# Decoder layer on eight cores: opening loads, diagonal blocks, key projection and late weight splits rearranged

### What does this kernel compute?

```python
def _L0_attn_ref(x, Wq, Wk, Wv, Wo, Wdown, Wup):     # 16 heads of 32, rank 32
    q, k, v = heads(x @ Wq.T), heads(x @ Wk.T), heads(x @ Wv.T)
    q_r = jnp.einsum('bhtd,dr->bhtr', q, Wdown)       # the same for k_r and v_r
    scores = jnp.einsum('bhqr,bhkr->bhqk', q_r, k_r) / np.sqrt(r)
    y_r = jnp.einsum('bhqk,bhkr->bhqr', softmax(scores), v_r)
    y = jnp.einsum('bhtr,rd->bhtd', y_r, Wup)
    return y.transpose(0, 2, 1, 3).reshape(B, T, D) @ Wo.T

x = x + _L0_attn_ref(_layernorm(x), ...)              # x: (16, 112, 512)
x = x + _L0_xattn_ref(_layernorm(x), ctx, mask, ...)  # ctx: (16, 375, 512)
x = x + _L0_ffn_ref(_layernorm(x), W1, W2, W3)        # (fwht(silu(x @ W1.T) * (x @ W3.T))) @ W2.T
```

### What was edited?

- The two 32 x 32 matrices are loaded once each into a tile `blocks`, and GpSimd copies them to the eight places on the diagonals; TensorE's fold waits for these copies (`blocks_done`) and not for loads.
- ScalarE runs a one-element Exp at the start. Its order is then x of row 0, first query weight chunk, x of row 1; VectorE takes the lower part of x of row 0 ahead of that of the first weight chunk.
- The loads of query weight chunks 1 to 3 wait for x (chunk 1 for row 0, chunks 2 and 3 for row 1), and each later load of the opening waits for a landing one turn later in the list.
- The key projection goes over input channels 0 and 1 for all outputs, then (behind the fold of the queries) over channels 2 and 3, where it went over all channels for output tiles 0 and 1 and then 2 and 3. ScalarE's copy of the first keys moves behind the value weight's second upper part.
- In the feed-forward part the lower parts of the second half of g1 and of g2 move to later steps (one at step 9, two at 11, one at 12; before two at 9 and two at 11).

```diff
--- before.py
+++ after.py
@@ -61,7 +61,7 @@
 LATE_HI = {2: (("f5", 0),), 3: (("f5", 1),), 4: (("f6", 0),), 5: (("f6", 1),), 6: (("f7", 0), ("f7", 1)), 7: (("g0", 0),), 8: (("g0", 1),),
            9: (("g1", 0), ("g1", 1)), 10: (("g2", 0),), 11: (("g2", 1),), 12: (("g3", 0),), 13: (("g3", 1),)}
 LATE_LO = {2: (("f5", 0),), 3: (("f5", 1),), 4: (("f6", 0),), 5: (("f6", 1),), 6: (("f7", 0), ("f7", 1)), 7: (("g0", 0),), 8: (("g0", 1),),
-           9: (("g1", 0), ("g1", 1)), 11: (("g2", 0), ("g2", 1))}
+           9: (("g1", 0),), 11: (("g1", 1), ("g2", 0)), 12: (("g2", 1),)}
 
 ROW_PARTS = ("wo",)
 
@@ -92,7 +92,7 @@
     return [part[index] for part in pair]
 
 
-SEMS = ("zeroed padded ones_done consts_done ident_in diag_in had_in small_in wide_in bo_in "
+SEMS = ("zeroed padded ones_done consts_done ident_in diag_in blocks_done had_in small_in wide_in bo_in "
         "stats_done aggr_done veps_done rstd_done xn_done xt_ready x32_done wq_hi wq_lo xt_hi_done xt_lo_done "
         "folds_ready folds_done split_hi split_lo "
         "k_ready ks_done q_ready qraw_done qf_ready qs_done v_ready v_done "
@@ -148,6 +148,7 @@
         yst, ymv, ysc = sb("yst", [T, NB, 6]), sb("ymv", [T, NB, 2]), sb("ysc", [T, NB, 2])
         mx = sb("mx", [T, 2, KC])
         total, rtotal = sb("total", [T, 2, KC]), sb("rtotal", [T, 2, KC])
+        blocks = sb("blocks", [DH, 2, DH])
         fence, fence_act = sb("fence", [1, 1]), sb("fence_act", [1, 1])
         stage = sb("stage", [P, 13888])
 
@@ -224,9 +225,11 @@
             for j in range(NB):
                 sp.dma_start(x[:, j], dram["x"][:, j]).then_inc(x_in[j], 16)
             for c in range(KC):
+                if c:
+                    sp.wait_ge(x_in[c // 2], 16)
                 sp.dma_start(raw[0][:, c * D:(c + 1) * D], dram["wq"][:, c * D:(c + 1) * D]).then_inc(wq_in[c], 16)
             turns = [(name, half) for name in ("wk", "wv", "ctx0", "xk") for half in range(2)]
-            landed = x_in + [wq_in[0], wq_in[1], wq_in[3]] + [arrived[turn] for turn in turns]
+            landed = [x_in[1], wq_in[0], wq_in[1], wq_in[3]] + [arrived[turn] for turn in turns]
             for n, (name, half) in enumerate(turns):
                 sp.wait_ge(landed[n], 16)
                 load(name, (half,))
@@ -290,6 +293,15 @@
             pool.wait_ge(s["consts_done"], 2)
             for j in range(NB):
                 inverse_deviation(0, j)
+            pool.wait_ge(s["diag_in"], 32)
+            pool.wait_ge(s["zeroed"], 2)
+            pool.wait_ge(s["rstd_done"], NB)
+            for g in range(HQ):
+                r = slice(DH * g, DH * g + DH)
+                for n, dst in enumerate((down_bd, up_bd)):
+                    if g or n:
+                        pool.wait_ge(s["blocks_done"], 2 * g + n)
+                    pool.tensor_copy(dst[r, r], blocks[:, n]).then_inc(s["blocks_done"], 1)
             for u in range(UNITS):
                 normalise(u)
             pool.wait_ge(s["wide_in"], 48)
@@ -321,24 +333,24 @@
                     last = pe.transpose(out[:, c * T:(c + 1) * T], xn[:, j, c * P:(c + 1) * P], ident[0:T, 0:T])
                 last.then_inc(s["xt_ready"], 1)
 
-            def project(name, mts, out, ready):
+            def project(name, out, ready, cs=range(KC)):
 
                 w = [part[:].rearrange("p (c d) -> p c d", c=KC) for part in slots[0 if name == "wq" else SLOT[name]]]
-                for c in range(KC):
+                for c in cs:
                     if name == "wq":
                         pe.wait_ge(s["wq_lo"], c + 1)
-                    elif mts[0] == 0 and c % 2 == 0:
+                    elif c % 2 == 0:
                         split_ready(name, c // 2)
                     for low in range(2):
                         if name == "wq" and c == 0:
                             pe.wait_ge(s["xt_lo_done" if low else "xt_hi_done"], NB)
-                        for o, mt in enumerate(mts):
-                            at, m = out[o // 2][:, o % 2 * PT:(o % 2 + 1) * PT], slice(mt * P, (mt + 1) * P)
-                            first, done = c == 0 and low == 0 and o % 2 == 0, c == KC - 1 and low == 1
+                        for mt in range(KC):
+                            at, m = out[mt // 2][:, mt % 2 * PT:(mt % 2 + 1) * PT], slice(mt * P, (mt + 1) * P)
+                            first, done = c == 0 and low == 0 and mt % 2 == 0, c == KC - 1 and low == 1
                             last = pe.matmul(at, w[0][:, c, m], xt[low][:, c], start=first, stop=done, skip_group_check=True)
                             if not low:
                                 pe.matmul(at, w[1][:, c, m], xt[0][:, c], start=False, stop=False, skip_group_check=True)
-                            if done and o % 2:
+                            if done and mt % 2:
                                 last.then_inc(s[ready], 1)
 
             def cross_query(j, out):
@@ -497,17 +509,17 @@
             for j in range(NB):
                 transpose_x(0, j, bank[6 + j])
                 multiply_ones(WARM[1 + j])
-            project("wq", (0, 1, 2, 3), (bank[2], bank[3]), "q_ready")
-            pe.wait_ge(s["diag_in"], 16 * 2 * HQ)
+            project("wq", (bank[2], bank[3]), "q_ready")
+            pe.wait_ge(s["blocks_done"], 2 * HQ)
             pe.matmul(bank[5][:, 0:P], down_bd, down_bd, start=True, stop=True)
             pe.matmul(bank[5][:, P:2 * P], down_bd, up_bd, start=True, stop=True).then_inc(s["folds_ready"], 1)
-            project("wk", (0, 1), (bank[0],), "k_ready")
+            project("wk", (bank[0], bank[1]), "k_ready", range(2))
             pe.wait_ge(s["folds_done"], 2)
             for half in range(2):
                 pe.wait_ge(s["qraw_done"], half + 1)
                 pe.matmul(bank[6 + half][:, 0:2 * PT], fold_q[:], qraw[:, 2 * half:2 * half + 2].rearrange("p c n -> p (c n)"),
                           start=True, stop=True).then_inc(s["qf_ready"], 1)
-            project("wk", (2, 3), (bank[1],), "k_ready")
+            project("wk", (bank[0], bank[1]), "k_ready", range(2, KC))
             split_ready("wv")
             rows("wv", 0, bank[4][0:T, :]).then_inc(s["v_ready"], 1)
             pe.wait_ge(s["ks_done"], 2)
@@ -735,13 +747,14 @@
                     act.activation(hid[0][:, part[0], part[1]], fly[1][:, part[0], part[1]], ACT.Copy).then_inc(s["hid_hi_done"], 1)
 
             act.dma_start(ident[:], dram["ident"]).then_inc(s["ident_in"], 16)
-            act.wait_ge(s["zeroed"], 2)
-            for g in range(HQ):
-                r = slice(DH * g, DH * g + DH)
-                act.dma_start(down_bd[r, r], dram["wdown_t"]).then_inc(s["diag_in"], 16)
-                act.dma_start(up_bd[r, r], dram["wup"]).then_inc(s["diag_in"], 16)
+            for n, name in enumerate(("wdown_t", "wup")):
+                act.dma_start(blocks[:, n], dram[name]).then_inc(s["diag_in"], 16)
+
+
+            act.wait_ge(s["ones_done"], 1)
+            act.activation(fence_act[:], ones[0:1, 0:1], ACT.Exp)
+            own_x_hi(0)
             query_weight_hi(0)
-            own_x_hi(0)
             own_x_hi(1)
             query_weight_hi(1)
             query_weight_hi(2)
@@ -751,10 +764,10 @@
             raw_queries(0)
             raw_queries(1)
             split_hi("wv", 0)
-            own_keys(0)
             own_queries(0)
             own_queries(1)
             split_hi("wv", 1)
+            own_keys(0)
             own_keys(1)
             split_hi("ctx0", 0)
             split_hi("ctx0", 1)
@@ -1009,8 +1022,8 @@
                 statistics(0, j)
             for j in range(NB):
                 apply(0, j)
+            own_x_lo(0)
             query_weight_lo(0)
-            own_x_lo(0)
             own_x_lo(1)
             query_weight_lo(1)
             query_weight_lo(2)
```

### What does the profiler show before the change?

The page is one execution under the profiler, slowest core; times in us unless marked ns, Lnnn a source line. Parts: engine busy times, 40 slices in busy tenths (PEclk is TensorE's granted clock), DMA queues, the critical chain, the costliest instruction groups (busy, mean ns, idle before and its releaser), DMA issues.

```text
span 195.9 us, 3599 instructions; the slowest of 8 cores (193.8 to 195.9 us)
## 1 busy us (share of the span) xinstructions
PE 188.5 (96%) x1434; PEld 150.5 (77%) x1434; DVE 139.5 (71%) x258; ACT 99.0 (51%) x183; POOL 23.3 (12%) x40
## 2 busy tenths in 40 slices
PE   8689999999999999999999999999999899999994
PEld 8589877988777788778777677777777677777773
DVE  1393358999975744979497798888787888798202
ACT  0465555876682742565464653457667474714000
POOL 1300000561156000610002100300000000000000
PEclk9979999999999999999999999999999999999999
DMA  4999889999405000870469000500799000000101
GB/s 133 228 253 311 232 188 222 308 299 255 142 12 207 3 0 0 201 231 3 134 207 294 14 0 3 214 2 0 236 289 324 13 0 0 0 3 0 47 0 47
DMA packets 9891, 24.76 MB, mean 126 GB/s; under 512 B 1943, under 2 KB 3447, under 8 KB 9876
## 3 DMA queue, kind: packets, MB, share of 16 engines
q1 hardware_dynamic: 9348, 24.45, 42.6%
q10 hardware_dynamic: 528, 0.10, 0.3%
HBM read 24.08 MB, written 0.46 MB: 125 GB/s over the span
## 4 chain that ended last, share of the span: by engine, by line
PE 86%; DVE 5%; ACTq 3%; ACT 3%; issue 1%; POOL 0%; DVEq 0%; POOLq 0%
PE bank L86 20%; PE bank L88 19%; PE bank L87 19%; PE bank L350 4%; PE bank L338 3%; PE bank L433 3%; PE bank L421 3%; PE bank L477 3%; PE bank L437 3%; PE bank L392 2%; DVE slot_lo L854 2%; ACTq L741 2%; PE bank L340 2%; PE bank L471 2%; DVE stage L926 2%; ACTq L742 2%
## 5 line engine op out<-in xcount | busy, mean ns | idle before, releaser
L854 DVE TENSOR_TENSOR slot_lo<-raw,slot_hi 128x1024 fp32r<-128x1024 f32 (+1 forms) x40 | 48.8, 1235 | 10.7 <-ACT slot_hi L623 10.6
L623 ACT ACTIVATE slot_hi<-raw 128x1024 fp32r<-128x1024 f32 (+1 forms) x40 | 40.6, 1030 | 3.9 <-DMA raw<-in_wk 2.2
L86 PE MATMUL bank<-slot_hi,xt_hi 128*112 128x512 f32 x88 | 38.4, 437 | 0.2 <-DVE slot_lo L854 0.2
L88 PE MATMUL bank<-slot_hi,xt_lo 128*112 128x512 f32 x88 | 34.6, 394 | 0.0
L87 PE MATMUL bank<-slot_lo,xt_hi 128*112 128x512 f32 x88 | 34.5, 393 | 0.0
L86 PE MATMUL bank<-slot_hi 128*128 128x376 f32 (+1 forms) x56 | 21.2, 379 | 0.1
L87 PE MATMUL bank<-slot_lo,slot_hi 128*128 128x376 f32 (+1 forms) x56 | 20.2, 361 | 0.0
L88 PE MATMUL bank<-slot_hi,slot_lo 128*128 128x376 f32 (+1 forms) x56 | 20.1, 360 | 0.0
L88 PEld LDWEIGHTS bank<-slot_hi,xt_lo 128*112 128x112 f32 x88 | 15.3, 174 | 5.0
L86 PEld LDWEIGHTS bank<-slot_hi,xt_hi 128*112 128x112 f32 x88 | 15.4, 174 | 3.9 <-DVE slot_lo L854 0.4
L87 PEld LDWEIGHTS bank<-slot_lo,xt_hi 128*112 128x112 f32 x88 | 15.4, 176 | 3.2
(11 more groups left out here) (117 smaller groups left out, 324.0 us busy)
## 6 DMA issues: line engine op xcount, KB each, us to landing
raw<-in_f SPq DMA_DIRECT2D x16, 512.0 KB, 6.2
raw<-in_g SPq DMA_DIRECT2D x8, 512.0 KB, 5.9
raw<-in_ctx SPq DMA_DIRECT2D x4, 375.0 KB, 9.2
raw<-in_wq SPq DMA_DIRECT2D x4, 256.0 KB, 7.1
raw<-in_wk SPq DMA_DIRECT2D x2, 512.0 KB, 9.5
raw<-in_wv SPq DMA_DIRECT2D x2, 512.0 KB, 10.9
raw<-in_xk SPq DMA_DIRECT2D x2, 512.0 KB, 7.8
raw<-in_wo SPq DMA_DIRECT2D x8, 128.0 KB, 7.0
```

Of the source, the lines that this page charges most:

```text
L86: pe.matmul(out, w[0], m[0], start=start, stop=False, **kind)
L88: return pe.matmul(out, w[1], m[0], start=False, stop=stop, **kind)
L623: act.activation(hi, src, ACT.Copy).then_inc(s["split_hi"], 1)
L854: dve.tensor_tensor(lo, src, f32(hi), ALU.subtract).then_inc(s["split_lo"], 1)
```

### How fast was the old version?

| what | us |
|---|---|
| measured time, median of 3 runs (range) | 198.42 (197.85 to 200.47) |
| profiled execution, its own time | 198.25 |
| span of the slowest core (core 5) in that execution | 195.9 |
| spans of the eight cores | 193.8 to 195.9 |
| PE busy (share of the span) | 188.5 (96%) |
| PEld busy | 150.5 (77%) |
| DVE busy | 139.5 (71%) |
| ACT busy | 99.0 (51%) |
| POOL busy | 23.3 (12%) |

### What was predicted before the run?

TensorE was taken to bound the kernel, busy for 188.5 of 195.9 us. The terms 1.6 + 0.3 + 0.4 - 0.2 gave 2.1 us, so 196.3 us, with a range of 194.7 to 197.8 us.

### Did it help?

The kernel now needs 0.63% less time.

The changed kernel took 197.60 us (median of 21 runs, 196.63 to 221.74), against 199.57 us for the kernel before, measured again on the same chip (median of 21 runs, 197.38 to 221.35). In the list of most kernels a few runs had one die at a lower clock or lay more than 1.5% above the fastest (five runs of the kernel before took over 215 us), and the ratios and mean spans in this text are formed without them. The ratio to the kernel before is 0.9937, 95% interval 0.9911 to 0.9963, so the kernel is 0.6% faster: of 198.42 us that is 1.25 us, where 2.1 us were forecast. The profiled execution took 196.87 us.

What follows compares the result with a forecast made beforehand.

Steps and rivals of the forecast that it cites:

- late lower parts: Between 145 and 157 us: TensorE idles 0.7 us, partly behind two lower parts taken together; spreading them gives about 0.4 us.
- the start of the projection: Opening: three ScalarE transfers instead of nine and an early table load start TensorE's projection 1.6 us sooner.
- the 10.70 us: Opening of the kernel before: when TensorE begins to project, after 2.04 us idle, though transposes were over at 8.07 us.
- start at 9.1 us: Opening: expected projection start, with half of the 0.96 us for x and the first chunk left behind the last transpose.
- TensorE hardly pauses afterwards: Behind the projection's start: the reason given why the 1.6 us lies on the path and counts.
- keep TensorE fed: Opening: the key projection's new order and the stepped loads add no work and should not leave TensorE waiting.
- all friction: Opening: the earlier demand for weights costs perhaps 0.2 us.
- way to a slower kernel: Opening: stepped loads deliver query or key weights too late; a new pause with low clock costs over 1.6 us, giving 199.5 us.
- The clock: Behind the opening's pause: clock at 0.51 lost about 1.5 us on one core; a shorter pause may avoid it, 0.3 us counted.

Runs made afterwards that it cites:

- second group: Stepped loads alone and ScalarE's and GpSimd's part alone, run later on the first four kernels' chip beside the kernel before, whose mean span there was 194.50 us.

### Why the gain was 0.6% and not 1.1%

**The main cause.** Most of the measured gain is the late lower parts: VectorE's subtractions for the feed-forward weights g1 and g2, of which one now runs where two stood ahead of a product that TensorE waits for. With those four lower parts alone respread, the mean span (from first to last instruction, mean of the eight cores) fell by 0.72 us (194.58 to 193.86 us, 0.19 to either side). On every core of the changed kernel the stretch from the first value matmul to the end is about 0.86 us shorter (169.6 to 169.7 us, before 170.4 to 170.6). The rest is the opening. It ended about 0.3 us sooner in the traces. The mean spans can't tell that from nothing: with the new opening as well they were 193.53 to 193.82 us in three kernels, each 0.22 to 0.30 us to either side.

The opening can be read in seven traces, one execution each, as means of eight cores (the trace of the stepped loads alone is left out, since three of its cores had a mean clock of 0.983 to 0.990):

| opening, us | first projecting matmul | TensorE's pauses from there to the first value matmul | first value matmul (end of the opening) |
|---|---|---|---|
| old: kernel before; late parts alone | 10.06; 10.31 | 0.57; 0.29 | 24.13; 23.92 |
| ScalarE's part new, loads not stepped: that part alone; whole change without the steps | 9.89; 10.06 | 0.54; 0.23 | 23.72; 23.49 |
| both new: changed kernel; with the old key order; with the eight small loads back | 9.79; 9.66; 9.59 | 0.71; 0.81; 0.94 | 23.72; 23.66; 23.84 |

The two kernels with the same old opening differ by 0.25 us at the start and 0.21 us at the end, so a difference of one pair says little, and the groups say more.

**The step that failed: the start of the projection.** The forecast said that the projection would start 1.6 us sooner, because ScalarE's transfers and table load end earlier, and it counted all of that. It started 0.27 us sooner in the mean of the eight cores (10.06 to 9.79 us), by the groups above 0.5 us, and of that 0.3 us were left at the end of the opening. The part that frees ScalarE, made alone, took 0.23 us off the mean span with a ratio of 1.0006 (0.9976 to 1.0037). Three errors are in the step. First, the 10.70 us were read on the slowest core, and it was the slowest in part because of this start: the other cores started at 9.68 to 10.34 us, since ScalarE was free sooner on them (from 5.1 us on one, 7.7 us on the slowest). Second, the forecast took it for granted that x and the first weight chunk had landed. With ScalarE's part alone changed it is free by 3.6 us, and one core still waits for that chunk until 9.2 us and starts at 10.6 us. On the others the start is bound by the landing of x: in the changed kernel it came 5.08 us behind it on seven of eight cores. The forecast's start at 9.1 us was x landing at 3.96 us, which was the earliest of the eight, plus that chain; the mean landing was 4.5 us. Third, the forecast said that TensorE hardly pauses afterwards. That is so on the slowest core, but three other cores of the kernel before paused by 0.84 to 1.24 us for the key weight, and there an earlier start is lost again.

**The stepped loads: a gain at the start, taken back behind it.** The forecast said that they should keep TensorE fed, and put 0.2 us for all friction. They did not keep it fed: with them TensorE paused for 0.71 to 0.94 us, without them for 0.23 to 0.57 us. From 6 to 10 us the changed kernel and its two variants with the steps moved 196 to 199 GB/s in the mean of eight cores, at a busy share of 0.86 to 0.87, and the four kernels without the steps 234 to 263 GB/s, at 0.93 to 0.96. The likely reason, which no run shows by itself, is that fewer loads are in flight while a load of 512 KB waits for the landing of another. SyncE's issues bound the landings, since each waits for one: the first half of the key weight had landed by 12.4 us in the mean before and by 13.8 us after, the last query chunk by 10.9 and by 11.5 us. But the steps also give x, the first chunk and ScalarE's queue a clearer way, so the start comes earlier and more evenly (5.11 to 5.19 us behind x, against 5.41 and 5.61 us with ScalarE's part new and no steps). The net cost is near the 0.2 us of the forecast and not clear of the scatter: made alone, they lengthened the mean span by 0.24 us (0.29 to either side), and taken out of the changed kernel, they left 193.38 us, where two kernels with them on the same chip had 193.53 and 193.60 us. The forecast had named weights that come later than TensorE wants them as its way to a slower kernel; they did, but cost 0.4 us of pauses and not more than 1.6.

**The late lower parts: right in kind, half in size.** The forecast gave 0.4 us for a stretch in which TensorE idled 0.7 us, since it put only part of that to the two lower parts taken together. All of the idle time was theirs: it is gone on all eight cores, and with it about 0.86 us of the stretch; what the 0.17 us beyond the idle time are was not traced. The product that TensorE waits for now follows one lower part of 1.22 us and not two. The two lower parts at the later step cost nothing: TensorE was busy for all of the 19 us from 157 to 176 us, as before.

**The clock: small, as said.** In the profiled execution before, two cores had a stretch at 0.5 of the full clock, which is 1.2 of 2.4 GHz, and were the two slowest; after, none had. Over the runs a core whose mean clock is below 0.995 is 1.6 us longer (195.83 against 194.27 us before), and the kernel is timed by its slowest core. Such cores were 22 of 160 after and 35 of 176 before on the other chip, but 25 of 168 before in the second group. So no effect of the change on the clock is shown, and the 0.3 us given for it stay open.

**What stays open.** The three parts run alone add up to 0.72 + 0.23 - 0.24 = 0.71 us of the mean span, and the whole change gave 0.7 to 0.8 us against the kernel before on the other chip. Each part has an interval of 0.2 to 0.3 us to either side, so how they help or hinder each other is not known. The time of the slowest core fell by more, 1.25 us with an interval of 0.7 to 1.8 us; what lies beyond 0.86 + 0.3 us is within it. Within ScalarE's part the early table load and the new order of x and weights were not tried apart. The eight small loads put back, with the stepped loads in place, left the start at 5.1 us behind x on seven of eight cores, so the copies on GpSimd showed no gain there. The key projection's new order was worth nothing that could be measured with the stepped loads in place (TensorE reached the fold of the queries at 19.15 us with the old order and at 19.17 us with the new); without them it was not tried.

Two pages of the Trainium skill bear on this. "ScalarE: Activation LUTs", in its section "What ACT_TABLE_LOAD costs", gives 1283 ns for a table load; the trace agrees, with 1.28 us before and after.

"DMA: Bandwidth & Descriptors", under its specifications, gives about 358 GB/s as the limit of the memory for one core. The trace shows 357 GB/s on core 5 of the kernel before from 8.66 to 12 us and 184 GB/s in the 3.4 us behind that, so the rate is reached, but not held. Over the first 18 us no kernel here moved more than 234 GB/s in the mean of its cores.

### What carries over to other kernels?

Before time saved on one engine is counted, ask on every core, not on the slowest alone, what that engine would wait for next; here it was the landing of x, and on some cores that of the first weight chunk, which the old wait had hidden. Loads that wait for landings have to be judged by the transfer rate of the stretch, since they order the arrivals but can leave the transfers idle in between. A piece of side work of 1.2 us belongs behind, not ahead of, the small operation that the bound engine waits for; where the bound engine is busy for the rest of the span, such a move is worth its full idle time on every core, here 0.7 us of idle time and 0.86 us of the stretch.

### What did the runs show of the hardware?

An engine's own issue of loads can be slowed by what another engine has in flight: ScalarE's eight small loads took 0.44 us each at first and then up to 2.06 us in the kernel before, and kept it until 7.7 us on one core and until 5.1 us on another. With SyncE's bulk loads stepped, the same eight loads were over by 4.93 to 4.96 us on all eight cores, in two kernels.

The rate of transfers differed much between cores of one execution: from 6 to 10 us it was 111 GB/s on core 0 and 294 GB/s on core 1 of the changed kernel, at busy shares of 0.83 and 0.97. So the engines were busy 2.3 times as long for a byte on one core as on the other. The opening's end scatters by 2 us between the cores, and by its waits for loads this is the likeliest cause; it was not tested by itself.
